# First loads of a conditioned transformer block: x in rows of 4 KB, split over two queues, with the modulation weights behind it

### Which function is being tuned?

```python
sc = silu(cond)                                     # 32 x 256
scale = clip(sc @ scale_w.T + scale_b + 1.0, 0.1, 10.0)
shift = sc @ shift_w.T + shift_b
adaln = lambda x: x / max(norm(x) / 16, 1e-6) * norm_w * scale[:, None, :] + shift[:, None, :]
x = x + attention(adaln(x), mask, qkv_w, proj_w, proj_b)      # 16 heads of 16
h = adaln(x) @ w1.T + b1                            # 2048 columns
x = x + (silu(h[..., :1024]) * h[..., 1024:]) @ w2.T + b2
```

### What does the change do?

The host lays x out as [group, partition, tile, channel], so each partition's row of a group is 4 KB in one piece instead of four pieces of 1 KB. The first group's load becomes two loads of two tiles each, one on SyncE's queue and one on ScalarE's, each with its own semaphore; the squares of tiles 0 and 1 wait for the first alone. The modulation's weights become two loads: the scale's on SyncE's queue, behind x and the mask, and the shift's on ScalarE's, behind its half of x. The modulation waits for each ahead of its own products. The small load of biases (`vec`) moves from second to fourth on SyncE's queue.

```diff
-    x_v = x.rearrange("(g t p) c -> g p t c", g=GROUPS, t=TILES)
...
             if is0(g):
-                eng.wait_ge(x_first_loaded, 16)
+                eng.wait_ge(x_first_loaded[0], 16)
+                eng.wait_ge(x_first_loaded[1], 16)
...
                 if is0(g):
-                    sp.dma_start(x1[:], x_v[0]).then_inc(x_first_loaded, 16)
+                    sp.dma_start(x1[:, 0:2], x[0][:, 0:2]).then_inc(x_first_loaded[0], 16)
                     return
...
-                sp.dma_start(x_in[:], x_v[g]).then_inc(x_loaded, 16)
+                sp.dma_start(x_in[:], x[g]).then_inc(x_loaded, 16)
...
             load_x(0)
+            sp.dma_start(mask_raw[row_tile(0), :], mask).then_inc(mask_first_loaded, 16)
+            sp.dma_start(mod_sb[:, 0], mod_w[:, 0]).then_inc(mod_loaded, 16)
             sp.dma_start(vec[:], vecs).then_inc(vec_loaded, 16)
-            sp.dma_start(mask_raw[row_tile(0), :], mask).then_inc(mask_first_loaded, 16)
...
                 pe.wait_ge(cond_silu, 1)
-                pe.wait_ge(mod_loaded, 16)
                 for s in range(2):
+                    pe.wait_ge((mod_loaded, shift_w_loaded)[s], 16)
...
             act.dma_start(cond[:], cond_t).then_inc(cond_loaded, 16)
-            act.dma_start(mod_sb, mod_w).then_inc(mod_loaded, 16)
+            act.dma_start(x1[:, 2:4], x[0][:, 2:4]).then_inc(x_first_loaded[1], 16)
+            act.dma_start(mod_sb[:, 1], mod_w[:, 1]).then_inc(shift_w_loaded, 16)
...
-                wait_x(act, g)
                 if not is0(g):
+                    wait_x(act, g)
                     act.wait_ge(xt_done, CK * g)
                     act.wait_ge(x_inverted, g)
                 for t in tiles:
+                    if is0(g):
+                        act.wait_ge(x_first_loaded[t // 2], 16)
...
-        "x": np.asarray(x).reshape(BATCH * SEQ, C),
+        "x": np.asarray(x).reshape(GROUPS, TILES, P, C).transpose(0, 2, 1, 3),
```

More of the change, by code:

```diff
@@ L169, in block_kernel @@
         cond_silu, mod_done, heads_ready = sem("cond_silu"), sem("mod_done"), sem("heads_ready")
+        shift_w_loaded = sem("shift_w_loaded")
         zeroed = sem("zeroed")
         half_b1_ready, cond_tanh_done = sem("half_b1_ready"), sem("cond_tanh_done")
-        x_first_loaded, x_loaded, x_squared, x_powed = sem("x_first_loaded"), sem("x_loaded"), sem("x_squared"), sem("x_powed")
+        x_first_loaded = [sem("x_first_loaded_0"), sem("x_first_loaded_1")]
+        x_loaded, x_squared, x_powed = sem("x_loaded"), sem("x_squared"), sem("x_powed")
         x_inverted, x_normed, x_biased = sem("x_inverted"), sem("x_normed"), sem("x_biased")
```

### What does the profiler show before the change?

The page is one execution under the profiler, slowest core; times in us unless marked ns, Lnnn a source line. Parts: engine busy times, 40 slices in busy tenths (PEclk is TensorE's granted clock), DMA queues, the critical chain, the costliest instruction groups (busy, mean ns, idle before and its releaser), DMA issues.

```text
span 262.8 us, 7071 instructions
## 1 busy us (share of the span) xinstructions
PE 256.2 (97%) x2980; PEld 217.3 (83%) x2980; DVE 186.6 (71%) x295; ACT 155.0 (59%) x314; POOL 98.4 (37%) x95
## 2 busy tenths in 40 slices
PE   7999899999999999999999999999999999999996
PEld 7979787887787879897878889897878889988895
DVE  5765877499889867546989786546988776266653
ACT  5637584658679673654588774654586753155440
POOL 1384376607565534124077415024065521130000
PEclk9979999999999999999999999999999999999999
DMA  6953200000200000003000001000000000100002
GB/s 224 364 146 120 84 4 5 2 2 0 82 2 1 2 0 17 28 22 100 2 2 0 2 0 39 4 22 21 4 2 0 2 0 22 60 0 2 0 0 80
DMA packets 6798, 9.69 MB, mean 37 GB/s; under 512 B 1008, under 2 KB 5360, under 8 KB 6768
## 3 DMA queue, kind: packets, MB, share of 16 engines
q1 hardware_dynamic: 6480, 8.70, 10.1%
q10 hardware_dynamic: 288, 0.56, 0.6%
HBM read 7.15 MB, written 2.10 MB: 35 GB/s over the span
## 4 chain that ended last, share of the span: by engine, by line
PE 90%; DVE 4%; ACT 3%; issue 1%; POOL 1%; DVEq 0%; POOLq 0%; ACTq 0%
PE ps_m L316 31%; PE ps_m L619 13%; PE ps_a L316 10%; PE ps_c L316 5%; PE ps_c L566 4%; PE ps_a L529 4%; PE ps_a L511 3%; PE ps_c L543 3%; PE ps_a L619 2%; PE ps_c L619 2%; PE ps_c L324 2%; PE ps_c L552 2%; PE ps_a L431 1%; PE ps_a L373 1%; PE ps_c L491 1%
## 5 line engine op out<-in xcount | busy, mean ns | idle before, releaser
L316 PE MATMUL ps_m<-h_hi,w_hi 128*128 128x512 f32 x116 | 49.7, 428 | 0.0
L316 PE MATMUL ps_m<-h_lo,w_hi 128*128 128x512 f32 x116 | 45.6, 393 | 0.0
L316 PE MATMUL ps_m<-h_hi,w_lo 128*128 128x512 f32 x116 | 45.5, 392 | 0.0
L930 ACT ACTIVATE g_hi<-gate 128x512 fp32r<-128x512 f32 x32 | 20.3, 636 | 36.5 <-DVE gate L1425 36.5
L1058 POOL TENSOR_TENSOR s_sb<-s_sb,s_max 128x1024 f32<-128x1024 f32 x12 | 23.5, 1955 | 28.8 <-DVE s_max L1376 28.8
L1417 DVE SCALAR_TENSOR_TENSOR gate<-ps_m,vec,gate 128x512 f32<-128x512 f32 x28 | 20.9, 747 | 13.0 <-PE ps_m L316 11.7
L1080 POOL TENSOR_TENSOR g_lo<-gate,g_hi 128x512 fp32r<-128x512 f32 x11 | 14.2, 1295 | 39.8 <-ACT g_hi L930 39.8
L619 PE MATMUL ps_m<-w_hi,g_hi 128*128 128x256 f32 x96 | 27.8, 289 | 0.0
L619 PE MATMUL ps_m<-w_lo,g_hi 128*128 128x256 f32 x96 | 27.0, 281 | 0.0
L619 PE MATMUL ps_m<-w_hi,g_lo 128*128 128x256 f32 x96 | 27.0, 281 | 0.0
L316 PEld LDWEIGHTS ps_m<-h_hi,w_hi 128*128 128x128 f32 x116 | 21.8, 188 | 5.7 <-issue 0.6
(11 more groups left out here) (188 smaller groups left out, 622.9 us busy)
## 6 DMA issues: line engine op xcount, KB each, us to landing
out<-y SPq DMA_DIRECT2D x16, 128.0 KB, 1.7
x_in<-x SPq DMA_DIRECT2D x3, 512.0 KB, 3.9
gate<-weights SPq DMA_DIRECT2D x2, 512.0 KB, 6.0
y<-weights SPq DMA_DIRECT2D x2, 512.0 KB, 5.2
w_raw<-weights SPq DMA_DIRECT2D x2, 512.0 KB, 3.8
w_raw<-weights SPq DMA_DIRECT2D x3, 256.0 KB, 5.5
x<-x SPq DMA_DIRECT2D x1, 512.0 KB, 4.1
s_sb<-mod_w ACTq DMA_DIRECT2D x1, 512.0 KB, 4.9
```

The source lines that it names most:

```text
L316: last = pe.matmul(dst, lhs[a][:, k, lhs_at], rhs[b][:, k, rhs_at], start=(k == 0 and (a, b) == PARTS[0]), stop=(k == n - 1 and (a, b) == ...
L930: act.activation(g_hi[:, j, :], gate[:, j % 2, :], ACT.Copy).then_inc(g_hi_done, 1)
```

### How fast was the old version?

| | |
|---|---|
| time, median of 3 runs | 267.35 us (262.94 to 269.01) |
| the profiled execution's time | 264.57 us |
| its span | 262.8 us |
| TensorE busy | 256.2 us (97%) |
| VectorE, ScalarE, GpSimd busy | 186.6, 155.0, 98.4 us |
| first load of x, 512 KB: issue to landing | 4.1 us |
| modulation weights, 512 KB: issue to landing | 4.9 us |
| granted TensorE clock, 1.5 to 13.8 us | 1.00 |
| granted TensorE clock, 15.5 to 17.0 us | 0.50 |

### What happened to the run time?

The edit cost 0.63% of the run time.

The changed kernel took 266.03 us (median of 17 runs, 264.44 to 269.32); the kernel before took 264.20 us (median of 17 runs, 262.94 to 269.01). The ratio is 1.0063, with a 95% interval of 1.0033 to 1.0092: slower by about 1.7 us (0.0063 of 264.2), small against 2% but clear of noise. The three runs of before that were known earlier had a high median, 267.35 us, so the change can only be judged by the ratio. The ratio leaves out disturbed executions, those over 1.5% above the fastest of their own kernel (four of 17 before, one of 17 after); with all 17 of each, the means are 265.0 and 266.0 us.

What follows compares the result with a forecast made beforehand. The prediction took TensorE as the bound, busy 256.2 of 262.8 us. Gain 0 to 0.5 and loss 0 to 0.5 us, with the second queue's quicker drain, made about -0.3 us; it predicted 266.8 us, range 263.2 to 269.2.

Steps and rivals of the forecast that it cites:

- the sum: Over the kernel's start: gain 0 to 0.5 us, loss 0 to 0.5 us, about -0.3 us with the second queue's quicker drain.
- x wasn't what the start waited for: First x load: both halves and the power about 0.8 us sooner, but off the chain, as x_inv waits behind the modulation.
- quicker drain of a second queue: First loads on two queues: counted in the net of about -0.3 us, with no size of its own.
- the weights' landing: Scale weights, half the bytes but behind x and the mask: estimated to land at 5.3 us, ahead of 6.2.
- the warming products set the modulation's start: TensorE's start: warming products run until 6.16 us and set when the modulation starts; its weights do not.
- the biases: Vector of biases, second to fourth on its queue: about 1 us later, 0.5 us of slack, perhaps 0.5 us of loss.
- a moved low stretch: TensorE's first products at about half clock: shifting that stretch is worth up to 1.8 us either way.
- a doubled one: Late biases and first projection weights idle TensorE, low clock lasts twice as long: 270.2 us; chance of over 2% slower 0.06.

### Why was the prediction wrong?

The forecast was no change worth measuring, with a small gain, 0.3 us. The change made the kernel 0.63% slower (interval 0.33 to 0.92%), about 1.7 us, so the sign was wrong, though the change stayed within 2%. That the forecast time, 266.8 us, is near the 266.03 measured is luck: it starts from a median of three runs, 267.35 us, which 17 runs put at 264.20. Nor does the sum give it: 267.35 less 0.3 is 267.05 us.

**The main cause.** By the traces, splitting the first x load in two over both queues made the first loads come slower as a whole: 225 GB/s between 4 and 6 us, 341 before. The modulation's weights landed at 7.3 us instead of 6.1 us. TensorE stood idle for 1.26 us ahead of the modulation, and the scale table and `x_inv`, behind it in VectorE's order, came 0.8 us late. With x loaded whole again and the weights left where the change had put them, the rate was 344 GB/s, the weights landed at 6.2 us and `x_inv` came at 7.9 us. Its ratio, 1.0038 (1.0001 to 1.0074), leaves open how much of the time came back.

**Right: x wasn't what the start waited for.** The forecast said that both halves of x and the power made from it would come about 0.8 us sooner and bring nothing. The power came 0.72 us sooner, at 5.99 us, and `x_inv` waited for VectorE's turn. But only the first half landed sooner, 1.1 us, at 3.7 us; the second landed at 4.8 us, as the whole x had before. The squares of the first two tiles, which no longer wait for the rest, made the gain. So the quicker drain of a second queue, which the sum counted on, was shown by no run. The 4 KB rows alone, with nothing else changed, gave a ratio of 1.0016 (0.9991 to 1.0041).

**Wrong: the weights' landing.** This is the step that failed. The forecast had the scale's weights, moved behind x and the mask, at 5.3 us, ahead of the modulation's start at 6.2. That was an estimate with no row behind it, and it was off by 2.0 us: they landed 5.6 us after their issue at 1.65. The forecast also said that the warming products set the modulation's start and the weights did not. Before the change both were ready at almost the same time: the warming products ended at 6.16 us and the weights landed at 6.1, about 0.1 us before the modulation began. A load with 0.1 us to spare was moved back, and the forecast gave it 0.9 us. The Trainium skill, page "DMA: Bandwidth & Descriptors", section "Rules for kernel authors", has loads on several issuing engines share the same 16 DMA engines, so that spreading them saves only issue time. The traces agree that it brought no rate (225 GB/s with x on both queues, 341 before).

**Half right: the biases.** The forecast gave them 0.5 us of slack and 0.5 us of possible loss. They were taken 1.38 us later (7.69 against 6.31 us) and the chain of waits names them. But with the biases back in second place of the changed kernel VectorE had them at 4.9 us and waited for the modulation until 8.48; the kernel got no faster (1.0111, 1.0063 to 1.0158, from six executions). Two late loads bound together.

**Mis-sized: the clock.** The forecast priced a moved low stretch at up to 1.8 us either way, and a doubled one as the unlikely way to a slower kernel, from an idle TensorE before its first projection. The idle time came, one step earlier, and it made some executions slower by more than its own length. Executions by the clock that each reads (number: spans in us):

| kernel | 1.00 | 0.992 to 0.994 | 0.98 | other |
|---|---|---|---|---|
| before | 13: 260.8 to 261.3 | 21: 261.9 to 263.0 | 8: 265.0 to 265.3 | 7: 267.0 to 268.5 |
| changed | 3: 264.2 to 264.6 | 8: 262.6 to 263.2 | 2: 266.3 | 4: 264.6 to 264.7, 267.5 |
| gap alone | 4: 263.4 to 263.7 | 5: 261.8 to 262.1, 264.8 | 2: 265.1, 265.2 | 1: 266.7 |
| gap filled | 2: 261.9, 262.4 | 6: 263.0 to 263.7 | 2: 266.2, 266.3 | 2: 267.8, 267.9 |

"Gap alone" is the kernel before with three calls fewer of the warming products, so that TensorE stands idle 1.30 us ahead of the modulation while every load is in time; its ratio is 1.0065 (1.0031 to 1.0098). "Gap filled" is the changed kernel with two calls more, its loads still late; its ratio is 1.0042 (1.0019 to 1.0064).

Of the 49 executions of the kernel before, none lies above 263.3 and under 265.0 us. Of the two kernels with a gap, 6 of 17 and 5 of 12 do, at 263.4 to 264.8 us, and seven of these eleven are in the first column, though the records read full speed there. With the gap filled there are two, at 263.6 and 263.7 us. Against the 13 fastest of before (its seven of 267.0 us and more read 0.999 or 1.00 too, so the reading alone doesn't sort them), the first column is 2.5 us later with the gap alone, 1.1 us with the late loads and the gap filled, and 3.4 us with the change, which has both. In the profiled execution with the gap alone, from this column, the modulation's 16 products right behind the gap took 3.60 us instead of 2.32.

The low stretch of 10.3 us in the profiled execution of the changed kernel, against 3.4 us in that of before, is a poor measure of the change: that execution is from the column of 0.98, where the kernel before has eight of its 49.

**The shares.** In the two columns in which the gap alone costs nothing (0.992 to 0.994 but for one execution, and 0.98), the change costs 0.75 us (medians 262.95 against 262.2) and 1.0 us (266.3 against 265.3), and the gap filled costs 0.95 us in both: this is lateness. At a reading of exactly 0.994 alone the kernel before has only four executions, 262.6 to 263.0 us, and the difference to the changed kernel's 262.95 is 0.1 us, so the figure is soft. The remaining 0.7 to 0.95 us of the 1.7 is then the clock, as an estimate. The ratios alone can't divide it: the intervals of 1.0042 and 1.0063 overlap, and with all executions counted the gap filled is on average no faster (266.1 us) than the change (266.0 us).

**Open.** Why two loads of x move less than one isn't settled. The modulation's weights were also two loads of 256 KB in the kernel with x whole, and it kept 344 GB/s; so two pieces of 2 KB rows on two queues don't do it by themselves. Whether it is four large loads against three, the half of x on ScalarE's queue, or one more large load on that queue wasn't tried; two halves of x on SyncE's queue would have told. Nor does the rate explain every landing: with the biases in second place it was 306 GB/s, and the scale's weights, issued 0.46 us later, still landed at 7.2 us.

### What carries over to other kernels?

Before moving a load back, read how long before its use it landed: here it was 0.1 us, and nothing was gained by having another operand earlier. Check the DMA rate of the stretch before assuming that the same bytes in another order arrive in the same time. A gap of a microsecond in TensorE's work near the start can cost more than its own length, so a late operand is dearer there than the chain shows. Products that fill the gap can take back only that part: with them the executions of 264 to 265 us were gone and those of 262 us back, but the loads were as late.

### What did the hardware show?

- With one 512 KB tile loaded as two halves on two queues, all first loads together moved 225, 251 and 214 GB/s between 4 and 6 us in three kernels, and 306 in a fourth where the biases came second. With one whole load it was 341, 394, 344 and 382. Each figure is from one execution, and 341 and 394 are from the same loads, so a difference of 50 GB/s says little; that of 306 to 341 is no larger.
- The recorded clock isn't always the clock. In the kernel with only the gap the records read 1.00 throughout, while the modulation's products took 3.60 us instead of 2.32:

```profile
6.20:9.80 3.60, 3.60 (x17) 3.60 (x18) 2.09 (x11) 1.79 (x5) 1.13 (x2) 1.00 1.06 389
```

  The durations of equal products are the better witness. The Trainium skill, page "TensorE: Matmul & The Clock Gate", section "Seeing it yourself", warns that the clock's trace events can be unreliable; this run bears it out.
- Of one kernel's executions the span takes a few values rather than a spread: before, of 30 executions 8 lay within 260.8 to 261.3 us, 13 within 261.9 to 262.9 us, 3 at 265.2 and 265.3 us, and 6 within 267.0 to 268.5 us. A change can act by moving executions from one group to another, which a single profile doesn't show.
